# Splitting the first loads by use, and moving query work, at the start of a gated cross-attention and expert kernel

**Profile.** How to read it: one execution, slowest core, us unless ns; L and a number is a source line. 1 busy time by engine, 2 the same in 40 slices (tenths; PEclk the granted TensorE clock), 3 DMA queues, 4 the chain that set the end, 5 groups by cost and what they waited for, 6 DMA issues and landing times.

```text
span 36.9 us, 831 instructions; the slowest of 8 cores (35.0 to 36.9 us)
## 1 busy us (share of the span) xinstructions
PE 29.4 (80%) x301; PEld 19.2 (52%) x301; DVE 23.2 (63%) x82; ACT 15.8 (43%) x40; POOL 10.7 (29%) x26
## 2 busy tenths in 40 slices
PE   1997299997999569597599999999995399989200
PEld 1330296842359112242485748897973399769000
DVE  0870575039558698999366093626998798978300
ACT  0293001360003996396990006973067909910000
POOL 4400061065691039400005400072002871083000
PEclk9999999999999999999999999999999999999999
DMA  0088660679200000000000000000000000000220
GB/s 0 0 165 264 172 198 0 67 270 416 100 0 0 0 0 0 0 0 0 0 18 0 0 0 0 0 18 0 9 0 0 0 0 0 0 0 0 71 61 10
DMA packets 1299, 1.70 MB, mean 46 GB/s; under 512 B 144, under 2 KB 912, under 8 KB 1296
## 3 DMA queue, kind: packets, MB, share of 16 engines
q1 hardware_dynamic: 1008, 1.32, 12.1%
q10 hardware_dynamic: 288, 0.34, 3.2%
HBM read 1.52 MB, written 0.13 MB: 45 GB/s over the span
## 4 chain that ended last, share of the span: by engine, by line
PE 59%; DVE 12%; DMA 10%; ACT 8%; issue 4%; DVEq 0%; ACTq 0%
DMA first_sb<-first_w 10%; PE ps L427 7%; PE ps L459 6%; PE ps L437 6%; PE ps L422 5%; PE ps L464 5%; PE ps L480 4%; PE ps L409 3%; PE ps L496 3%; DVE act_w L701 3%; PE ps L470 2%; PE ps L475 2%; PE ps L432 2%; PE ps L415 2%; ACT probsT L329 2%
## 5 line engine op out<-in xcount | busy, mean ns | idle before, releaser
L329 ACT ACTIVATE probsT<-ps 128x512 f32<-128x512 f32 x8 | 4.1, 602 | 3.5 <-PE ps L444 3.5
L629 DVE TENSOR_REDUCE neg_max<-ps 128x4 f32<-128x512 f32 x8 | 5.1, 684 | 0.8 <-PE ps L427 0.8
L422 PE MATMUL ps<-ident,mask_add 128*128 128x512 bf16 x8 | 3.7, 508 | 0.8 <-ACT frame L373 0.6
L503 PE MATMUL ps<-const-bfloat16-1.0 128*128 128x512 bf16 x7 | 3.4, 625 | 0.8 <-PEq L854 0.8
L459 PE MATMUL ps<-probsT,keys 128*32 128x128 f32 x64 | 3.3, 279 | 0.7 <-ACT probsT L329 0.7
L464 PE MATMUL ps<-probsT,ones_pad 128*32 128x128 f32 x64 | 3.2, 273 | 0.0
L308 ACT ACTIVATE xcT<-ps 128x128 f32<-128x128 f32 x2 | 0.6, 278 | 6.2 <-PE ps L406 6.2
L480 PE MATMUL ps<-x1cT,up_sb 128*128 128x128 f32 x24 | 3.2, 275 | 0.0
L254 POOL TENSOR_TENSOR rstd<-var_eps,power 128x1 f32<-128x1 f32 x2 | 1.1, 572 | 6.6 <-DVE var_eps L656 6.6
L347 ACT ACTIVATE relu<-ps 128x512 f32<-128x512 f32 (+1 forms) x4 | 1.9, 489 | 2.8 <-PE ps L480 2.8
L317 ACT ACTIVATE ps<-mask_add 128x512 f32<-128x512 bf16 x5 | 2.9, 607 | 0.2 <-DVE neg_max L629 0.2
(11 more groups left out here) (109 smaller groups left out, 59.6 us busy)
## 6 DMA issues: line engine op xcount, KB each, us to landing
up_sb<-up_w SPq DMA_DIRECT2D x1, 384.0 KB, 3.8
down_sb<-down_w SPq DMA_DIRECT2D x1, 384.0 KB, 4.3
first_sb<-first_w ACTq DMA_DIRECT2D x1, 264.0 KB, 3.6
x_mask_sb<-x_mask SPq DMA_DIRECT2D x2, 128.0 KB, 3.7
wo_sb<-wo_w SPq DMA_DIRECT2D x1, 136.0 KB, 4.0
out<-x SPq DMA_DIRECT2D x2, 64.0 KB, 1.6
wk_sb<-wk_w ACTq DMA_DIRECT2D x1, 64.0 KB, 4.2
```

The source lines that it names most:

```text
L329: act_e.activation(probsT[:, j, g, :, :].rearrange("p i q -> p (i q)"), second(j, g), ACT.Exp)\
L422: pe.matmul(first(j, g), mask_add[:, j, :], ident16[:, :].unsqueeze(1).to_broadcast([P, IN_GROUP, P]), start=True, stop=False)
L503: pe.matmul(bank(3), nc.const_aps.tensor(1.0, [P, P], BF16), nc.const_aps.tensor(1.0, [P, BANK], BF16), start=True, stop=True)
L629: dve.tensor_reduce(neg_max[:, j, g * IN_GROUP:(g + 1) * IN_GROUP], first(j, g).rearrange("p (i k) -> p i k", k=P), AX.X, ALU.max, negate= ...
```

**Starting point.**

| quantity | value |
|---|---|
| time, median of 3 runs | 39.83 us (39.18 to 40.8) |
| time of the profiled execution | 38.72 us |
| span of its slowest core (core 0) | 36.9 us |
| spans of cores 0 to 7 | 36.9, 35.1, 35.0, 36.8, 36.4, 35.1, 36.8, 35.1 us |
| mean granted TensorE clock, cores 0 to 7 | 1.000, 1.000, 0.996, 1.000, 1.000, 0.992, 1.000, 1.000 |
| TensorE busy, core 0 | 29.4 us (80% of the span) |
| VectorE busy, core 0 | 23.2 us (63%) |
| ScalarE busy, core 0 | 15.8 us (43%) |
| GpSimd busy, core 0 | 10.7 us (29%) |
| first_w, 264 KB, issue to landing, core 0 | 3.6 us |
| x with mask, 128 KB each, issue to landing, core 0 | 3.7 us (median of two) |
| wk_w, 64 KB, issue to landing, core 0 | 4.2 us |
| chain that ended last, core 0 | PE 59%, VectorE 12%, DMA 10%, ScalarE 8%, issue 4% |

**Reference program.**

```python
# x [16,128,128], context [16,128,128], mask [16,1,128,128], g_xattn, g_ffn [1]; 16 heads of 8
def xattn(value, key, query, mask):          # value = key = context, query = layernorm(x)
    v, k, q = proj(value, Wv, bv), proj(key, Wk, bk), proj(query, Wq, bq)
    scores = einsum('bhqd,bhkd->bhqk', q, v) / sqrt(8)
    scores = where(mask == 0, -1e9, scores)
    attn = softmax(scores)
    out = einsum('bhqk,bhkd->bhqd', attn, k)
    return merge_heads(out) @ Wo.T + bo
def ffn(h):                                  # 8 experts of 64, 2 groups, top 2 of one group, shared part of 256
    idx, w = route(sigmoid(h @ Wg.T), bias)  # weights normalised, times 2.5
    return sum_over_experts(w * relu(h @ up.T)**2 @ down.T) + relu(h @ s_up.T)**2 @ s_down.T
x = x + tanh(g_xattn) * xattn(context, context, layernorm(x), mask)
x = x + tanh(g_ffn) * ffn(layernorm(x))
```

**Modification.** The x of batch 0 is loaded alone (64 KB), and x of batch 1 follows with both masks (192 KB). The query weights leave the first block on ScalarE's queue (264 to 200 KB) and join the key weights in the second (64 to 128 KB). There are eight warm-up products instead of six, and the single one behind the value products is gone. The bias of batch 0's queries is added by ScalarE instead of VectorE. On TensorE the masks of batch 0 stand behind its query projection; batch 1's transposition and query projection stand right behind batch 0's scores, ahead of the key and gate products and of batch 1's masks. On VectorE the mask of batch 0 is converted behind `v_only`, and the statistics of batch 1 stand ahead of the scaling of batch 0's queries.

```diff
-WARM_UP = 6
+WARM_UP = 8
...
-    ("ctx", LOCAL * P), ("wv", P), ("wq", P), ("bq", 1), ("bv", 1), ("bk", 1), ("bo", 1), ("gates", 2),
+    ("ctx", LOCAL * P), ("wv", P), ("bq", 1), ("bv", 1), ("bk", 1), ("bo", 1), ("gates", 2),
     ("head_scale", IN_GROUP), ("head_rows", IN_GROUP), ("pad", 2)))
+QK_COLS, QK_WIDTH = columns((("wq", P), ("wk", P)))
...
         def x_in(j):
-            return x_mask_sb[:, j, 0:P].bitcast(F32)
+            return x_first_sb[:, :] if j == 0 else x_mask_sb[:, 0:P].bitcast(F32)
 
         def mask_in(j):
-            return x_mask_sb[:, j, P:2 * P]
+            return x_mask_sb[:, (1 + j) * P:(2 + j) * P]
...
-            sp.dma_start(x_mask_sb[:, 0, :], x_mask[:, 0, :]).then_inc(s_x[0], 16)
-            sp.dma_start(x_mask_sb[:, 1, :], x_mask[:, 1, :]).then_inc(s_x[1], 16)
+            sp.dma_start(x_first_sb[:, :], x_first[:, :]).then_inc(s_x[0], 16)
+            sp.dma_start(x_mask_sb[:, :], x_mask[:, :]).then_inc(s_x[1], 16)
             sp.dma_start(wo_sb[:, :], wo_w[:, :]).then_inc(s_wo, 16)
-            sp.wait_ge(s_wk, 16)
+            sp.wait_ge(s_qk, 16)
             sp.wait_ge(s_x[1], 16)
...
+            def add_query_bias(j):
+                act_e.wait_ge(s_q_scaled, j + 1)
+                act_e.activation(qT[:, j, :], q_scaled[:, j, :], ACT.Identity, bias=first_c("bq")).then_inc(s_qT, 1)
...
             act_e.dma_start(first_sb[:, :], first_w[:, :]).then_inc(s_first_in, 16)
-            act_e.dma_start(wk_sb[:, :], wk_w[:, :]).then_inc(s_wk, 16)
+            act_e.dma_start(qk_sb[:, :], qk_w[:, :]).then_inc(s_qk, 16)
             act_e.activation(table[:, :], nc.const_aps.tensor(1.0, [P, 1], F32), ACT.Exp).then_inc(s_table, 1)
             copy_xcT(0)
-            copy_rstd(0)
             act_e.wait_ge(s_first_in, 16)
             act_e.wait_ge(s_v_ps, 2)
             act_e.activation(vT[:, 1, :], v_ps(1), ACT.Identity, bias=first_c("bv")).then_inc(s_vT1, 1)
+            copy_rstd(0)
             act_e.activation(tanh_g[:, :], first_c("gates"), ACT.Tanh).then_inc(s_tanh, 1)
+            add_query_bias(0)
             act_e.wait_ge(s_v_only0, 1)
             act_e.activation(vT[:, 0, :], v_ps(0), ACT.Identity, bias=first_c("bv")).then_inc(s_vT0, 1)
...
-            act_e.wait_ge(s_q_scaled, 2)
-            act_e.activation(qT[:, 1, :], q_scaled[:, 1, :], ACT.Identity, bias=first_c("bq")).then_inc(s_qT, 1)
+            add_query_bias(1)
...
             project_values(0)
             project_values(1)
-            keep_busy(1)
             pe.wait_ge(s_ident, 1)
             turn_x(0)
+            spread_rstd(0)
+            pe.wait_ge(s_qk, 16)
+            project_queries(0)
             pe.wait_ge(s_ident16, 1)
             pe.wait_ge(s_mask[0], 1)
-            put_mask(0, 0)
-            spread_rstd(0)
-            put_mask(0, 1)
-            project_queries(0)
-            put_mask(0, 2)
-            put_mask(0, 3)
+            for g in range(GROUPS):
+                put_mask(0, g)
             pe.wait_ge(s_v_only0, 1)
             pe.wait_ge(s_qT, 1)
             for g in range(GROUPS):
                 first_scores(0, g)
+            turn_x(1)
+            spread_rstd(1)
+            project_queries(1)
+            pe.wait_ge(s_vT1, 1)
+            for j in range(LOCAL):
+                pe.matmul(k_ps[:, j * P:(j + 1) * P], first_c("ctx")[:, j * P:(j + 1) * P], qk_c("wk"), start=True, stop=True)
+            pe.wait_ge(s_wo, 16)
+            pe.wait_ge(s_centre, 1)
+            pe.matmul(gate_ps, centre, wo_c("gate"), start=True, stop=True).then_inc(s_k_ps, 1)
             pe.wait_ge(s_mask[1], 1)
             pe.wait_ge(s_vT0, 1)
             put_mask(1, 3)
-            turn_x(1)
...
-            spread_rstd(1)
-            project_queries(1)
             pe.wait_ge(s_rstd_row, 2)
             put_mask(1, 0)
+            pe.wait_ge(s_q_scaled, 2)
+            put_mask(1, 1)
             pe.wait_ge(s_keys, 2)
             pe.wait_ge(s_gate, 1)
             put_mask(1, 2)
-            pe.wait_ge(s_q_scaled, 2)
-            put_mask(1, 1)
...
             statistics(0)
             centre_x(0)
-            convert_mask(0)
             dve.wait_ge(s_first_in, 16)
             dve.wait_ge(s_v_ps, 1)
...
+            dve.wait_ge(s_x[1], 16)
+            convert_mask(0)
+            statistics(1)
             scale_queries(0)
-            dve.wait_ge(s_q_scaled, 1)
-            dve.tensor_scalar(qT[:, 0, :], q_scaled[:, 0, :], first_c("bq"), None, ALU.add).then_inc(s_qT, 1)
-            statistics(1)
             centre_x(1)
             convert_mask(1)
```

More of the change, by code:

```diff
@@ L57, with build @@
 FIRST_COLS, FIRST_WIDTH = columns((
-    ("ctx", LOCAL * P), ("wv", P), ("wq", P), ("bq", 1), ("bv", 1), ("bk", 1), ("bo", 1), ("gates", 2),
+    ("ctx", LOCAL * P), ("wv", P), ("bq", 1), ("bv", 1), ("bk", 1), ("bo", 1), ("gates", 2),
     ("head_scale", IN_GROUP), ("head_rows", IN_GROUP), ("pad", 2)))
+QK_COLS, QK_WIDTH = columns((("wq", P), ("wk", P)))
 WO_COLS, WO_WIDTH = columns((("wo", P), ("woT", P), ("gate", EXPERTS), ("gate_b", EXPERTS)))
-def build(nc, x_mask, first_w, wk_w, wo_w, up_w, down_w, out):
+def build(nc, x_first, x_mask, first_w, qk_w, wo_w, up_w, down_w, out):
     ctx = ExitStack()
@@ L70, in sem @@
             return ctx.enter_context(nc.semaphore(name))
-        x_mask_sb = sb("x_mask_sb", [P, LOCAL, 2 * P], I32)
+        x_first_sb = sb("x_first_sb", [P, P])
+        x_mask_sb = sb("x_mask_sb", [P, (1 + LOCAL) * P], I32)
         first_sb = sb("first_sb", [P, FIRST_WIDTH])
-        wk_sb = sb("wk_sb", [P, P])
+        qk_sb = sb("qk_sb", [P, QK_WIDTH])
         wo_sb = sb("wo_sb", [P, WO_WIDTH])
@@ L143, in x_in, with qk_c @@
         def x_in(j):
-            return x_mask_sb[:, j, 0:P].bitcast(F32)
+            return x_first_sb[:, :] if j == 0 else x_mask_sb[:, 0:P].bitcast(F32)
         def mask_in(j):
-            return x_mask_sb[:, j, P:2 * P]
+            return x_mask_sb[:, (1 + j) * P:(2 + j) * P]
         def first_c(name):
             return first_sb[:, FIRST_COLS[name][0]:FIRST_COLS[name][1]]
+        def qk_c(name):
+            return qk_sb[:, QK_COLS[name][0]:QK_COLS[name][1]]
         def wo_c(name):
@@ L201, in build @@
         s_x = [sem(f"s_x{j}_in") for j in range(LOCAL)]
-        s_first_in, s_wk, s_wo, s_up_in, s_down_in = (
-            sem(f"s_{n}_in") for n in ("first", "wk", "wo", "up", "down"))
+        s_first_in, s_qk, s_wo, s_up_in, s_down_in = (
+            sem(f"s_{n}_in") for n in ("first", "qk", "wo", "up", "down"))
         s_out = [sem(f"s_out{j}") for j in range(LOCAL)]
@@ L418, in project_queries @@
                 pe.wait_ge(s_xcT, j + 1)
-                pe.matmul(q_ps, first_c("wq"), xcT[:, j, :], start=True, stop=True).then_inc(s_q_ps, 1)
+                pe.matmul(q_ps, qk_c("wq"), xcT[:, j, :], start=True, stop=True).then_inc(s_q_ps, 1)
             def put_mask(j, g):
@@ L822 @@
         "wv": np.asarray(L0_xattn_Wv).T,
-        "wq": np.asarray(L0_xattn_Wq).T,
         "bq": column(L0_xattn_bq),
@@ L832 @@
     shared = {
-        "wk_w": np.asarray(L0_xattn_Wk).T,
+        "qk_w": side_by_side(QK_COLS, {"wq": np.asarray(L0_xattn_Wq).T, "wk": np.asarray(L0_xattn_Wk).T}),
         "wo_w": side_by_side(WO_COLS, {
@@ L845 @@
         mine = slice(core * LOCAL, (core + 1) * LOCAL)
-        x_of = x[mine].transpose(1, 0, 2).view(np.int32)
+        x_of = x[mine]
+        masks = mask[mine].transpose(2, 0, 1).reshape(P, LOCAL * P)
         own = {
-            "x_mask": np.concatenate([x_of, mask[mine].transpose(2, 0, 1)], 2),
+            "x_first": x_of[0],
+            "x_mask": np.concatenate([x_of[1].view(np.int32), masks], 1),
             "first_w": side_by_side(FIRST_COLS, {"ctx": context[mine].transpose(2, 0, 1).reshape(P, LOCAL * P), **weights}),
@@ L852 @@
         in_maps.append({n: np.ascontiguousarray(arrays[n])
-                        for n in ("x_mask", "first_w", "wk_w", "wo_w", "up_w", "down_w")})
+                        for n in ("x_first", "x_mask", "first_w", "qk_w", "wo_w", "up_w", "down_w")})
     nc = bacc.Bacc("TRN2", target_bir_lowering=False, num_devices=1)
```

**Forecast.** The prediction took TensorE's rate in the first ten microseconds to bound the slowest cores. It summed 1.8 + 0.4 + 0.5 - 0.3 = 2.4 us off 39.83, giving 37.4 us, range 36.4 to 39.0.

**Outcome.** Faster: a run takes 4.9% less time than it did.

The changed kernel takes 37.21 us (median of 4 runs, 37.13 to 37.33); the kernel before, run beside it, 39.5 us (median of 4, 39.08 to 40.8). The ratio is 0.951, 95% interval 0.946 to 0.957. Comparisons leave out executions in which one die ran at a lower clock than the other, or which took over 1.5% longer than the fastest of the same kernel; of these four of before, 39.08 and 39.18 us remain, and the ratio rests on them.

What follows compares the result with a forecast made beforehand.

Steps and rivals of the forecast that it cites:

- The lower rate as the bound: First ten microseconds: TensorE's rate sets the slowest cores; durations fit 1.2 GHz on core 0, 2.4 GHz on core 1.
- Its price of 1.8 us: Before the first scores: two more warm-up products put all cores on the short course, 1.8 us off the slowest.
- Idle time as the condition: Between warm-up and first weights: core 0 idles 0.91 us, core 1 only 0.42; warm-up to about 4.4 us should bridge it.
- 0.3 us lost by later values: Value products behind the longer warm-up: core 1 may lose 0.3 us by starting values later.
- 0.4 us ahead of the first scores: Query bias moved from VectorE (0.98 us) to ScalarE (some 0.4 us): counted as 0.4 us gained on all cores.
- the way to the other side: Query weights, mask and second x landing a microsecond later keep TensorE at the lower rate: 40.7 us; chance of slower 0.04.
- 0.5 us behind the first scores: Second batch's scores start 3.8 us after the first's instead of 4.37, by earlier transposition and projection: 0.5 us saved.
- The rest merely shifts: Chain through maxima, exponentials and experts: all gains lie ahead of it, so it only moves earlier.

**Why the time was forecast right, and its parts were not.**

**Main cause.** TensorE starts at half rate and reaches the full one only some time after: four mask products of 512 columns take 1.91 us at the one and 1.02 at the other. Before, it reached the full rate late on four of eight cores, and the slowest core sets the time. With two more warm-up products in the changed kernel all eight cores do the four mask products of the first batch in 1.02 or 1.03 us. With those two products taken out of the changed kernel again, two cores need 1.91 us and one 1.56, and the kernel takes 38.08 and 38.47 us instead of 37.21. That is 1.1 us by the times and 1.4 us by the ratios to the kernel before (0.988 and 0.951), of a gain of 1.9 us (4.9% of 39.1 us, the middle of the two times of before that are compared). The new order alone, in the kernel before, gave a ratio of 0.989, about 0.4 us, and it takes 0.33 us off a core at the higher rate between first scores and the transposition of the maxima. What is left is small, and the split loads' part in it, and in how well the warm-up works, is open.

**The lower rate as the bound: right.** The prediction read from products that take twice as long that the slow cores run at 1.2 GHz while the granted clock shows 1.00, and it held the warm-up for the cure. With four warm-up products instead of six in the kernel before, all eight cores ran at the lower rate to 7.9 us at least, and the one time compared was 39.34 us.

**Its price of 1.8 us: the mis-sized step.** That was the whole distance of core 0 from core 1, 36.9 to 35.1 us. By the timelines it has three parts: weights that came 0.48 us later (4.39 against 3.91), 0.96 us more from there to the first scores (4.63 against 3.67), and 0.42 us more up to the transposition of the maxima (5.96 against 5.54; core 0's stands here, core 1's below).

```profile
14.98 0.23 PE L452 MATMUL ps<-ident,max 128*128 128x128 bf16 x1
```

The warm-up can act on the last two, 1.38 us; taking its two products out of the changed kernel costs 1.1 to 1.4 us, and earlier weights would be the work of the loads. In the kernel before, eight warm-up products alone gave 38.15 us in the one execution of four that is compared, against 38.5 to 39.0, but over all executions no gain (median 39.09 against 38.91 us).

**Idle time as the condition: wrong.** The prediction took the idle time before the first weights, 0.91 us on the slow core and 0.42 on the fast one, as what parts them. With eight warm-up products and the lighter first block in the old order, one core had no idle time at all, and its product at 6.17 us still took 0.63 us, against 0.38 on another core of that execution, while a third idled 0.99 us and did its value products in the short 0.71 us. With six in the changed kernel, a core that idled 0.27 us stayed slow and one that idled 0.47 us did not. The runs show that more work ahead leaves fewer cores late (in the old kernel all eight with four products and four with six; in the changed kernel, at the masks, three with six and none with eight), and that cores differ in their moment; what sets a core's moment stays open. The Trainium skill, "TensorE: Matmul & The Clock Gate", section "What's actually happening", says that the number of slow products differs between runs of one kernel; by that, one profile can't tell which core will be late, and the spans of the kernel before are in line with it: core 1 took 35.1 us in the profiled execution and between 35.1 and 37.9 in eighteen others, though late weights are in those spans too.

**Why the whole change is steadier than its parts.** In the changed kernel some cores still rise late, core 4 for one:

```profile
4.17 1.22 PE L418 MATMUL ps<-first_sb 128*128 128x128 f32 x4
5.19 0.42 PE L415 MATMUL ps<-frame,xc 128*128 128x128 f32 x1
5.42 0.79 PE L424 MATMUL ps<-frame,rstd 128*128 128x128 f32 x2
6.07 0.54 PE L428 MATMUL ps<-xcT,qk_sb 128*128 128x128 f32 x2
6.45 1.03 PE L431 MATMUL ps<-ident,mask_add 128*128 128x512 bf16 x4
```

Its first products are at the lower rate. But the masks, the longest piece ahead of the scores, now stand behind the query projection, for which the weights land at 5.3 to 6.1 us, and by then the rate is up. Its span is 34.7 us. In the old order, with the same warm-up and first block, a core that rose about as late needed 4.60 us from value products to first scores and 36.2 us in all, where this one needed 3.35. That the order is what steadies the kernel is argued from these two cores and not shown by itself: with the new order, eight warm-up products and the old loads, two cores of a profiled execution of 38.41 us still did their masks at the lower rate.

**0.3 us lost by later values: the right kind, smaller.** With six warm-up products in the changed kernel the value products start at 3.52 to 4.13 us, with eight at 3.77 to 4.22. On cores 4 to 6 the chain of waits of the changed kernel starts with the warm-up products themselves, which end at 4.34 us.

**0.4 us ahead of the first scores: right on most cores, given back on the slowest.** The bias on ScalarE takes 0.40 us, where it took 0.98 on VectorE on the cores of before that reach the full rate early (0.56 to 0.68 on the four that reach it late). Seven cores of the changed kernel need 2.93 to 3.48 us from value products to first scores, against 3.54 to 3.74 on the fast cores of before. The eighth, core 7, needs 4.14: its masks land with the second x at 5.9 us, and the conversion takes 0.96 us while a GpSimd product runs from 5.74 to 6.78 us. The Trainium skill, "SBUF — State Buffer", section "Terms", says that VectorE and GpSimd share a port pair which one of them holds for a whole instruction; the trace agrees, as the conversion ends at 6.86 us, just behind the product, and takes 0.22 to 0.23 us on the seven others, where it starts before that product. The late transfer was named as the way to the other side; it came (masks and second x at 5.0 to 5.9 us, query weights at 5.3 to 6.1), without the lower rate, and cost one core. With six warm-up products two cores met the same product, with conversions of 0.98 and 0.58 us.

**0.5 us behind the first scores: the shift was right, the gain was not.** The second batch's scores start 3.83 us behind the first batch's instead of 4.37, where 3.8 was forecast. Only 0.33 us arrives, 5.54 to 5.21 us at the transposition of the maxima. In the kernel before, TensorE's scores and VectorE's splitting of the maxima ended together, at 13.09 and 13.07 us; core 1:

```profile
11.95 1.14 PE L427 MATMUL ps<-v_only,qT 32*128 32x512 f32 x8
12.06 0.67 DVE L638 CAST max<-neg_max 128x16 bf16<-128x16 f32 x1
...
12.76 0.31 DVE L640 TENSOR_TENSOR max<-neg_max,max 128x16 bf16<-128x16 f32 x1
...
13.12 0.23 PE L452 MATMUL ps<-ident,max 128*128 128x128 bf16 x1
```

In the changed kernel TensorE's scores end 0.54 us earlier, counted from the first batch's, and then it waits 0.24 us for VectorE. There the splitting begins 0.56 us earlier, but meets more of a GpSimd product, and its first step takes 0.90 us instead of 0.67: in both kernels it ends 0.04 us behind that product. Here the chain now leads through VectorE, which is part of why its share rose from 12% to 24%.

**The rest merely shifts: right.** 21.93 to 21.97 us on every core of both profiles.

**The sum.** Forecast was 2.4 us from 39.83, measured 1.9 us from about 39.1. The base was some 0.7 us too high, being the median of three scattered times, and the gain 0.5 us too large; the two made up for each other, so that 37.4 stands beside 37.21, by luck. As a ratio the forecast was 0.939, outside the measured 0.946 to 0.957.

**Open.** What the split loads do by themselves. In the two profiles that have them all, with eight and with six warm-up products, the first weights are in use by 4.22 us on all sixteen cores. In the six profiles without, the latest core has them at 4.65 to 5.48 us; one of the six had the lighter first block but x and mask still together, and there it was 4.93 us. With the old loads in the changed kernel one execution took 36.93 us and three 38.3 to 38.4, against 37.13 to 37.33 with the split ones. So the split loads may be what lets eight warm-up products reach every core, which no comparison here shows. Against them stand the masks that came late on core 7, and the query weights, with whose landing, at 5.5 to 6.0 us, the chain of waits starts on cores 0 to 2.

**What to carry to other kernels.**

In a kernel on eight cores the slowest core counts, so read all eight timelines and look for the stretch where they part; here everything behind one instruction took the same 21.95 us, and the search was over in the first third. Take the distance between a slow and a fast core apart before you price a cure, since late data and a slow engine both sit in it. When the slowest of eight cores sets the time, look at every execution and not at the best ones alone, as how often a core is late is part of the result. When a wait is shortened, look at what would be waited for next: here 0.54 us won on TensorE were worth 0.33, as VectorE's work beside GpSimd came last.

**What the runs showed of the hardware.**

Cores of one execution that do the same work without idle time can differ by about two microseconds in when TensorE reaches its higher rate. With eight warm-up products and the lighter first block, core 4 worked from 0.76 us on and still took 0.63 us for a product at 6.17 us, for which core 6, equally busy, took 0.38 us at 5.39:

```profile
5.39 0.38 PE L419 MATMUL ps<-frame,rstd 128*128 128x128 f32 x2
```

The granted clock in the profile's windows from 4 to 7 us was 1.00 on both. VectorE instructions that started during a GpSimd product of 1.04 us ended just behind it: the mask conversion, 0.22 us otherwise, took 0.96; the bias of the kernel before 0.98; and the first step of splitting the maxima 0.67 or 0.90, by how early in the product it started.
